# A transformer block on eight cores: weights laid out by the host, loads without waits, products kept in PSUM, a root in pointer-scalar steps, and keep-warm matmuls only at the start

## The chip, the cores and the metric

The kernel runs as one program on the 8 cores of one Trainium2 chip. Each core computes 8 of the 64 sequences, alone; the cores exchange nothing. The time is device microseconds of the slowest core, as the median of repeated runs; lower is better.

## The reference

One block of a conditioned transformer. x is (64, 64, 288): 64 sequences of 64 tokens with 288 channels. cond is (64, 288).

```python
ada = silu(c) @ W_ada + b_ada                 # 288 -> 6*288, one row per sequence
shift_msa, scale_msa, gate_msa, shift_mlp, scale_mlp, gate_mlp = split(ada, 6)
h = layernorm(x) * (1 + scale_msa) + shift_msa          # eps 1e-6
x = x + gate_msa * attention(h)      # 16 heads of 18; softmax(q k / sqrt(18)) v, then W_proj
h = layernorm(x) * (1 + scale_mlp) + shift_mlp
x = x + gate_mlp * (gelu(h @ W_fc1 + b_fc1) @ W_fc2 + b_fc2)    # 288 -> 1152 -> 288
```

## The kernel before, in words

A core has 512 tokens: four tiles of 128 tokens (two sequences each), in two halves of two tiles. The whole work is written out by hand as one order of instructions for each of the five engines, with counting semaphores between them; there is no loop that a planner orders.

TensorE's order (L993 to L1082) is: 5 dummy matmuls (`keep_warm`, L908, bf16, 128x512), three small transposes of the conditioning row, 10 more dummies, the first part of the ada product (L1018), the transposes of the first norm of half 0 (L830), 3 dummies, the q and k products of half 0 (L859), values (L895), scores (L927), the late part of the ada product (L904), and then the attention of four tiles, interleaved with q and k of half 1: scores, transposes of the probabilities (L937), weighed values (L950), transposes of the outputs (L962, L963), projection (L972). Each call of `scores`, `transpose_probs` and `weigh_values` begins with one dummy matmul (KEEP_WARM = 1, 20 of them). Then come the MLP products: up (L885), down (L988). The second norm's transposes of tiles 2 and 3 stand between `down(0)` and `down(1)`.

The big products are computed with split operands: every weight and every activation is a high part (float32r) and a low part (what is left), and three products are added (PASSES). 288 channels are two blocks of 128 and a rest of 32, which stands several times in one block. ScalarE makes the high parts of the weights (`split_hi`, L409), GpSimd the low parts (L356, L366), and of the MLP's first half also `g_lo` (L387) and x + gate * bias (`add_fc2_bias`, L379, L381). VectorE does the norms, the modulation (`modulate`, L604 and L607), the softmax's maximum and subtraction, the outputs, and both residual adds (`add_attention`, L674 and L676; `add_mlp`, L720 and L724). In each residual add the product is taken out of PSUM into `u_tmp` in SBUF, multiplied by the gate, and then added to x. 1/sqrt(var + eps) is computed by `statistics` (L555): a shift and a subtraction give a first guess, three Newton rounds of three operations follow (L573, L577, L581), over both tiles of a half at once, and in the attention over one tile with other work put between the steps. `sums(1)`, which waits for the second half of x, stands in VectorE's order ahead of the modulation of half 0 (L755).

The loads are issued by SyncE in one order (L277 to L329), each row block of a weight on its own, the rest of 32 rows four times over. Loads for the MLP wait until the stage that holds the attention's weights is free (L319), those of W_fc2 are issued by GpSimd between its subtractions (L371). The six ada rows of each sequence are stored to DRAM and read back spread over the partitions (L316). PSUM has a ring of three banks for the large products: a product may start when the bank's user three places earlier has been read (`RING_ORDER`, `released`, `claim`).

Of the kernel before, what the change touches and what calls it, by code (L numbers as in the profile page):

```python
# [22 lines left out]
P = 128  # L23
# [35 lines left out]
WARM_UP, WARM_UP_MORE, WARM_UP_LAST = 5, 10, 3  # L59
KEEP_WARM = 1  # L60
# [11 lines left out]
def block_program(nc, x, cond, w_qkv, b_qkv, w_proj, b_proj, w_fc1, b_fc1, w_fc2, b_fc2, w_ada, b_ada, out):  # L72
    x_t = x.rearrange("(t s) q c -> t (s q) c", s=2)
    out_t = out.rearrange("(t s) q c -> t (s q) c", s=2)
# [3 lines left out]
    with ExitStack() as ctx:  # L78
# [15 lines left out]
        bfc2_row = sb("bfc2_row", [P, C])  # L94
        ident = sb("ident", [P, P])
        fold = sb("fold", [P, L])

        cond_sb = sb("cond_sb", [B, C])
# [4 lines left out]
        wada = ada_space[0:KADA + 1, :].rearrange("p (k n) -> p k n", k=3)  # L103
# [5 lines left out]
        h = sb("h", [P, NT, 3 * P])  # L109
# [16 lines left out]
        ada_sb = sb("ada_sb", [P, C])  # L126
        table = sb("table", [1, 2])
        warm = sb("warm", [P, TOK], mybir.dt.bfloat16)

        mlp_stage = sb("mlp_stage", [P, 3, FF])  # L130
        qkv_stage = [mlp_stage[:, n, 0:3 * C] for n in range(3)]
        fc1_stage = [mlp_stage[:, n, :] for n in range(3)]
        fc2_stage = [mlp_stage[:, n, 0:FC // 3 * C] for n in range(3)]
        stats = sb("stats", [P, NT, 6])
        moments = sb("moments", [P, NT, 2])
        var_eps, newton, rstd = (sb(name, [P, NT]) for name in ("var_eps", "newton", "rstd"))
# [10 lines left out]
        s_cond, s_b_ada = sem("s_cond"), sem("s_b_ada")  # L147
        s_wada = [sem(f"s_wada{n}") for n in range(3)]
        s_x = [sem(f"s_x{g_}") for g_ in range(HALVES)]
        s_bias = sem("s_bias")  # L150
        s_qk_ld, s_v_ld = ([sem(f"s_{kind}_ld{n}") for n in range(3)] for kind in ("qk", "v"))
        s_proj_ld, s_proj_zero = sem("s_proj_ld"), sem("s_proj_zero")
# [8 lines left out]
        s_ident, s_zero, s_rest_zero, s_ones = sem("s_ident"), sem("s_zero"), sem("s_rest_zero"), sem("s_ones")  # L161
        s_fold = sem("s_fold")
        s_gap_zero = sem("s_gap_zero")


        s_cond_tr, s_mod_mm, s_mod_tr = sem("s_cond_tr"), sem("s_mod_mm"), sem("s_mod_tr")
# [5 lines left out]
        s_silu, s_cond_t, s_qk = sem("s_silu"), sem("s_cond_t"), sem("s_qk_read")  # L172
# [18 lines left out]
        def released(kind, *n):  # L191
# [3 lines left out]
            if kind == "fc2":  # L195
                return s_fc2, (n[0] + 1) * len(PARTS)
            if kind == "ada":
                return s_ada_row, 4
# [14 lines left out]
        def split_block(loaded, value, raw, hi, lo):  # L213
            splits.append((loaded, value, raw, hi, [(raw, hi, lo)]))
# [892 lines left out]
```

## Time and profile before

| | us |
|---|---|
| median of 3 runs | 116.24 (116.22 to 117.72) |
| the profiled execution, its own time | 117.12 |
| span of its slowest core (core 7), which the rows show | 115.3 |
| spans of the 8 cores | 112.3 to 115.3 |
| TensorE busy, core 7 | 98.9 (86%) |
| VectorE busy | 70.8 (61%) |
| ScalarE busy | 53.9 (47%) |
| GpSimd busy | 41.9 (36%) |

All times in rows are us from the start of the span, on the slowest core unless a core is named; 1.8 us of the profiled execution lie outside the span. PE is TensorE, PEld its weight loads, DVE VectorE, ACT ScalarE, POOL GpSimd, SP SyncE. PEclk is the granted clock as a share of full speed: 1.00 is 2.4 GHz, 0.50 is 1.2 GHz. Names are the program's with their numbers left out: `wfc` is wfc1 or wfc2.

### The profile page before, as it was taken

To read this page: it belongs to the slowest core of one execution; us is meant where nothing else is said; L and a number is where in the kernel's file an instruction comes from. 1 tells how busy PE (TensorE), PEld (TensorE's weight loads), DVE (VectorE), ACT (ScalarE), POOL (GpSimd) and SP (SyncE) were. 2 spreads that over 40 slices of the span, in tenths; PEclk is the share of its full clock that TensorE was granted. 3 is DMA by queue.
4 is the path that set the end of the run, shared out by engine and by line. 5 is a ranking of instruction groups with operands and counts; after the bars stand their busy time and mean duration, and the time that the engine had idled before them with its cause. 6 is when DMAs were issued, how large, how long until landed. Compare 5 with 4: busy or idle time off the path is not lost.

```text
span 115.3 us, 2453 instructions; the slowest of 8 cores (112.3 to 115.3 us)
## 1 busy us (share of the span) xinstructions
PE 98.9 (86%) x965; PEld 82.3 (71%) x965; DVE 70.8 (61%) x199; ACT 53.9 (47%) x111; POOL 41.9 (36%) x43
## 2 busy tenths in 40 slices
PE   4944838999999999999977939999999499999970
PEld 2314607998768898976853928586999399999960
DVE  5685089876392343038999999365999953542320
ACT  5000719057929285692094447145992113992000
POOL 7930351900000009288658000605588990000000
PEclk9999678599999999999999997699999998888887
DMA  1989996698300378995250000000000011000001
GB/s 37 222 198 265 242 225 156 199 315 144 114 6 13 85 200 218 198 213 143 83 159 0 0 0 0 0 6 0 0 0 3 0 57 51 0 0 0 22 29 51
DMA packets 6438, 10.53 MB, mean 91 GB/s; under 512 B 750, under 2 KB 4281, under 8 KB 6428
## 3 DMA queue, kind: packets, MB, share of 16 engines
q1 hardware_dynamic: 5996, 8.91, 30.7%
q0 software_dynamic: 432, 1.48, 6.6%
q8 instruction: 7, 0.11, 0.4%
q14 instruction: 3, 0.02, 0.1%
HBM read 9.76 MB, written 0.63 MB: 90 GB/s over the span
## 4 chain that ended last, share of the span: by engine, by line
PE 57%; DVE 22%; DMA 8%; issue 5%; SPq 3%; ACT 2%; DVEq 0%
PE ring L859 13%; PE ring L988 10%; PE ring L885 9%; DMA x_sb<-in_x 8%; PE ring L972 5%; PE score L927 5%; PE pv L950 3%; DVE rstd L581 3%; PE ring L895 2%; DVE newton L577 2%; DVE x L676 2%; DVE newton L573 2%; DVE probs L626 2%; DVE stats L553 2%; PE score L830 2%
## 5 line engine op out<-in xcount | busy, mean ns | idle before, releaser
L366 POOL TENSOR_TENSOR wfc<-mlp_stage,wfc 128x864 fp32r<-128x864 f32 (+2 forms) x6 | 13.9, 2317 | 34.3 <-ACT wfc L409 34.1
L859 PE MATMUL ring<-tok,wqkv 128*128 128x256 f32 x112 | 16.4, 306 | 2.4 <-ACT tok L432 2.4
L859 PEld LDWEIGHTS ring<-tok,wqkv 128*128 128x128 f32 x112 | 15.3, 208 | 4.0 <-issue 3.4
L885 PE MATMUL ring<-tok,wfc 128*128 128x256 f32 x126 | 16.6, 294 | 0.1
L885 PEld LDWEIGHTS ring<-tok,wfc 128*128 128x128 f32 x126 | 16.0, 203 | 0.7 <-ACT g L478 0.4
L988 PE MATMUL ring<-wfc,g_hi 128*128 128x288 f32 x72 | 15.3, 308 | 0.0
L988 PEld LDWEIGHTS ring<-wfc,g_hi 128*128 128x128 f32 x72 | 12.3, 204 | 0.0
L478 ACT ACTIVATE g<-ring,bfc 128x256 f32<-128x256 f32 x18 | 8.4, 468 | 7.3 <-PE ring L885 7.0
L911 PE MATMUL score<-warm 128*128 128x512 bf16 x26 | 9.9, 492 | 1.5 <-DVE warm L726 1.5
L988 PE MATMUL ring<-wfc,g_lo 128*128 128x288 f32 x36 | 11.0, 307 | 0.0
L451 ACT ACTIVATE probs<-probs 128x512 f32<-128x512 f32 x8 | 5.0, 629 | 10.2 <-DVE probs L626 10.1
L927 PEld LDWEIGHTS score<-qkt 18*64 18x64 f32 x256 | 8.1, 133 | 2.0 <-issue 2.0
L927 PE MATMUL score<-qkt 18*64 18x64 f32 x256 | 9.2, 220 | 0.0
L972 PE MATMUL ring<-wproj,ot 126*128 126x288 f32 (+1 forms) x24 | 8.3, 472 | 0.9 <-ACT ot L464 0.9
L387 POOL TENSOR_TENSOR g_lo<-g,g_hi 128x256 fp32r<-128x256 f32 x9 | 6.6, 736 | 6.6 <-ACT g_hi L483 6.4
L356 POOL TENSOR_TENSOR wqkv<-mlp_stage,wqkv 128x576 fp32r<-128x576 f32 (+1 forms) x4 | 4.2, 1054 | 10.4 <-ACT wqkv L409 10.1
L483 ACT ACTIVATE g_hi<-g 128x256 fp32r<-128x256 f32 x18 | 7.5, 418 | 0.6
L436 ACT ACTIVATE qkt<-ring 128x512 f32<-128x512 f32 x8 | 4.7, 595 | 6.0 <-PE ring L859 6.0
L619 DVE TENSOR_REDUCE row_max<-score 128x8 f32<-128x512 f32 x8 | 5.5, 686 | 3.0 <-PE score L927 3.0
L988 PEld LDWEIGHTS ring<-wfc,g_lo 128*128 128x128 f32 x36 | 7.3, 203 | 0.0
L972 PEld LDWEIGHTS ring<-wproj,ot 126*128 126x128 f32 (+1 forms) x24 | 4.4, 212 | 3.5 <-issue 1.8
L626 DVE TENSOR_TENSOR probs<-score,row_max 128x512 f32<-128x512 f32 x8 | 5.5, 690 | 2.2 <-PE pt L937 1.9
(113 smaller groups left out, 171.5 us busy)
## 6 DMA issues: line engine op xcount, KB each, us to landing
mlp_stage<-in_L_cond_W_fc POOLq DMA_DIRECT2D x3, 432.0 KB, 3.8
mlp_stage<-in_L_cond_W_fc SPq DMA_DIRECT2D x2, 576.0 KB, 4.7
ada_space<-ada_scratch SPq DMA_DIRECT2D x4, 288.0 KB, 9.3
ada_space<-ada_scratch SPq DMA_DIRECT2D x2, 576.0 KB, 10.1
ada_space<-in_L_cond_W_ada SPq DMA_DIRECT2D x1, 972.0 KB, 11.7
ada_space<-in_L_cond_W_ada SPq DMA_DIRECT2D x1, 648.0 KB, 8.0
x_sb<-in_x SPq DMA_DIRECT2D x2, 288.0 KB, 6.3
mlp_stage<-in_L_cond_W_qkv SPq DMA_DIRECT2D x2, 288.0 KB, 8.0
```

What stands on the lines that cost most here:

```text
L366: pool.tensor_tensor(lo, raw, hi, ALU.subtract).then_inc(s_w_lo, 1)
L387: pool.tensor_tensor(g_lo[:, c, :], g32[:, c % 2, :], g_hi[:, c, :], ALU.subtract).then_inc(s_g_lo[0], 1)
L478: nc.scalar.activation(g32[:, c % 2, :], bank("fc1", g_, c)[:, 0:HT], ACT.Gelu_apprx_tanh, bias=bfc1[:, c:c + 1]).then_inc(s_gelu, 1)
L483: nc.scalar.activation(g_hi[:, c, :], g32[:, c % 2, :], ACT.Copy).then_inc(s_g_hi, 1)
L619: v.tensor_reduce(row_max[:, b, :], score[b][:, :].rearrange("p (n k) -> p n k", k=L), AXIS_X, ALU.max).then_inc(s_max, 1)
L626: v.tensor_tensor(probs[:, 4 * b:4 * b + 4, :].rearrange("p c (s k) -> p c s k", s=2), score[b][:, :].rearrange("p (c s k) -> p c s k", s= ...
L859: last = mm(to[:, which * HT:(which + 1) * HT], wqkv[:, of_w, cols(which * GROUPS + n)], tok[:, of_tok, half(g_)], start=k == 0, stop=k == ...
L885: last = mm(to[:, 0:HT], wfc1[:, of_w, cols(n)], tok[:, of_tok, half(g_)], start=k == 0, stop=k == len(PASSES) - 1)
L911: mm(place[:, :], warm[:, 0:P], warm[:, :], start=True, stop=True)
L927: last = mm(score[b][odd * L:(odd + 1) * L, at:at + L], qkt[rows, c, 0, seq], qkt[rows, c, 1, seq], start=True, stop=True)
L972: last = mm(to[:, 0:C], ot[0:rows, t % 2, n, :], wproj[0:rows, n, :], start=n == 0, stop=n == 2)
L988: last = mm(to[:, 0:C], a[:, c, cols(t % TH)], wfc2[:, w, c, :], start=c == 0 and a is g_hi and w == 0, stop=c == FC - 1 and a is g_lo)
```

## The change

- The host lays out the weights as the kernel wants them: x with its tokens by partition, cond transposed, each weight as its blocks of 128 rows, the rest of 32 rows repeated and with its bias rows. Every load is then one copy, and the three transposes of the conditioning row and their read-out are gone.
- q/k, v and W_fc1 have stages of their own. The loads of W_fc1 and W_proj wait for nothing; those of W_fc2 go into the stages of q/k and v once these are split, and are issued by SyncE.
- ScalarE's `split_hi` calls for W_fc1 and W_fc2 stand earlier in its order.
- `add_attention` and `add_mlp` multiply in place in PSUM and add from there. A bank of the ring is released later for it: pr by `s_x2`, fc2 by `s_y`.
- b_fc2 is added by one more matmul at the head of each `down`; ScalarE and VectorE make its split, and ScalarE waits for the bias loads ahead of its first table change. GpSimd's `add_fc2_bias` is gone.
- The root: each step for each tile alone, as a tensor_scalar whose factors are per-partition scalars; a Newton round is two steps.
- `sums(1)` stands behind the low parts of half 0. The q/k weights are split in the order A, B, rest. The ada rows are read out by one operation instead of four.
- `down(1)` stands ahead of the transposes of tiles 2 and 3. `h` has two tiles instead of four, so a new tile waits for the transposes of the old one.
- 24 dummy matmuls at the start and 3 ahead of the first q and k product; none after that.

```diff
-WARM_UP, WARM_UP_MORE, WARM_UP_LAST = 5, 10, 3
-KEEP_WARM = 1
+WARM_UP, WARM_UP_LAST = 24, 3
...
             if kind == "fc2":
-                return s_fc2, (n[0] + 1) * len(PARTS)
+                return s_y, (n[0] + 1) * len(PARTS)
...
-            return {"v": s_v, "ot": s_ot, "pr": s_pr}[kind], n[0] + 1
+            return {"v": s_v, "ot": s_ot, "pr": s_x2}[kind], n[0] + 1
...
+            sp.dma_start(cond_t[0:KADA, :, :], cond).then_inc(s_cond, 16)
             load_x(0)
+            sp.dma_start(wada_first[KADA:KADA + 1, 2, :], b_ada[0:2 * C].unsqueeze(0)).then_inc(s_ada_first, 16)
+            sp.dma_start(wada_first[0:KADA, :, :], w_ada_first).then_inc(s_ada_first, 16)
+            for n in range(3):
+                sp.dma_start(qk_stage[:, n, :], w_qk[n]).then_inc(s_qk_ld[n], 16)
             load_x(1)
+            sp.dma_start(v_stage[:, :, :], w_v).then_inc(s_v_ld, 16)
+            sp.dma_start(wada_late[KADA:KADA + 1, 2, :], b_ada[2 * C:ADA].unsqueeze(0)).then_inc(s_ada_late, 16)
+            sp.dma_start(wada_late[0:KADA, :, :], w_ada_late).then_inc(s_ada_late, 16)
+            for n in range(3):
+                sp.dma_start(fc1_stage[:, n, :], w_fc1[n]).then_inc(s_fc1_ld[n], 16)
+            sp.dma_start(wproj[:, :, :], w_proj).then_inc(s_proj_ld, 16)
+            for n, chunks in enumerate(fc2_groups):
+                sp.wait_ge(s_w_lo, 2 if n < 2 else 4)
+                sp.wait_ge(s_qkv_lo, 1 if n < 2 else 2)
+                sp.dma_start(fc2_stage[n], w_fc2[:, chunks, :]).then_inc(s_fc2_ld[n], 16)
...
             for n in range(GROUPS):
                 take_qk(0, n)
+            act.wait_ge(s_bias, 16 * 2)
+            nc.scalar.activation(bfc2[:, :], bfc2_row[:, :], ACT.Copy).then_inc(s_bfc2, 1)
...
+            def statistics(which, tiles, k, between=()):
+                step, between = s_ln[which], list(between)
+                def of_each(operation):
+                    nonlocal k
+                    for t in tiles:
+                        operation(t, slice(t, t + 1)).then_inc(step, 1)
+                    k += len(tiles)
+                    if between:
+                        between.pop(0)()
+                    dve.wait_ge(step, k)
...
+                of_each(lambda t, at: v.tensor_scalar(minus_half[:, at], var_eps[:, at], -0.5, None, ALU.mult))
+                for _ in range(NEWTON):
+                    of_each(lambda t, at: v.tensor_scalar(newton[:, at], rstd[:, at], rstd[:, at], minus_half[:, at], ALU.mult, ALU.mult))
+                    of_each(lambda t, at: v.tensor_scalar(rstd[:, at], newton[:, at], 1.5, rstd[:, at], ALU.add, ALU.mult))
...
-                v.tensor_tensor(u_tmp[:, t % 2, :], bank("pr", t)[:, 0:C], gate_a[:, t, :], ALU.mult).then_inc(s_pr, 1)
+                u = bank("pr", t)[:, 0:C]
+                v.tensor_tensor(u, u, gate_a[:, t, :], ALU.mult).then_inc(s_pr, 1)
                 dve.wait_ge(s_pr, t + 1)
-                v.tensor_tensor(x2[:, t, :], x_sb[:, t, :], u_tmp[:, t % 2, :], ALU.add).then_inc(s_x2, 1)
+                v.tensor_tensor(x2[:, t, :], x_sb[:, t, :], u, ALU.add).then_inc(s_x2, 1)
...
-                keep_warm(score[b], KEEP_WARM)
...
-                keep_warm(pt_ps[b], KEEP_WARM)
...
-                keep_warm(pv_ps, KEEP_WARM)
...
+                mm(to[:, 0:C], ones[:, :], bfc2[:, :], start=True, stop=False)
...
             down(0)
+            down(1)
             transpose_second_norm(2)
             transpose_second_norm(3)
-            down(1)
             up(1, 0, FC)
```

## Rows read from the trace of the kernel before

**Rows 1.** The first line of the page.
```profile
span 115.3 us, 2453 instructions; the slowest of 8 cores (112.3 to 115.3 us)
```

**Rows 2.** Windows by stage: length, then busy us (instructions) of each engine, clock, DMA.
```profile
10.20:17.50 7.30, 4.88 (x47) 3.17 (x48) 2.74 (x11) 2.82 (x8) 2.62 (x2) 0.77 1.07 243
...
17.50:29.70 12.20, 11.61 (x77) 10.88 (x77) 9.48 (x33) 7.24 (x18) 3.31 (x4) 0.86 0.81 204
29.70:53.70 24.00, 24.00 (x351) 19.69 (x350) 10.03 (x21) 15.05 (x28) 7.31 (x5) 1.00 0.56 127
53.70:69.00 15.30, 11.86 (x172) 8.98 (x173) 14.56 (x38) 7.05 (x13) 6.93 (x4) 1.00 0.19 59
...
75.80:91.30 15.50, 13.80 (x100) 12.51 (x101) 13.48 (x30) 8.24 (x20) 9.75 (x13) 1.00 0.01 2
```

**Rows 3.** The chain that ended last: start, us, what.
```profile
29.56 0.23 PE score L911
...
33.84 1.88 PE ring L859 x14
...
50.44 0.32 PE score L911
```

**Rows 4.** Timeline of the head: start, us, engine, line, operation, [idle before <-releaser].
```profile
12.64 1.54 PE L830 MATMUL ring<-ident,h 128*128 128x128 f32 x6
...
13.42 2.77 POOL L356 TENSOR_TENSOR wqkv<-mlp_stage,wqkv 128x576 fp32r<-128x576 f32 x2 [6.52 <-ACT wqkv L409]
...
14.77 0.82 DVE L553 BATCH_NORM_STATS2 stats<-x_sb 128x6 f32<-128x288 f32 x2 [4.34 <-DMA x_sb<-in_x]
...
15.92 0.42 DVE L604 TENSOR_TENSOR probs<-ring,mod_t 128x256 f32<-128x256 f32 x1
...
17.51 0.95 PE L859 MATMUL ring<-tok,wqkv 128*128 128x256 f32 x6 [2.04 <-ACT tok L432]
...
18.79 7.79 PE L859 MATMUL ring<-tok,wqkv 128*128 128x256 f32 x50 [0.33 <-ACT tok L432]
```

**Rows 5.** Timeline of VectorE and GpSimd, 53 to 66 us.
```profile
54.22 1.94 DVE L676 TENSOR_TENSOR x<-x_sb,u_tmp 128x288 f32<-128x288 f32 x1
...
59.05 4.16 POOL L366 TENSOR_TENSOR wfc<-mlp_stage,wfc 128x864 fp32r<-128x864 f32 x2 [2.13 <-ACT wfc L409]
...
59.34 1.73 DVE L577 SCALAR_TENSOR_TENSOR newton<-newton,var_eps 128x1 f32<-128x1 f32 x1
...
61.59 1.63 DVE L581 SCALAR_TENSOR_TENSOR rstd<-newton,rstd 128x1 f32<-128x1 f32 x1
...
64.47 0.15 DVE L577 SCALAR_TENSOR_TENSOR newton<-newton,var_eps 128x1 f32<-128x1 f32 x1
...
65.91 0.46 DVE L676 TENSOR_TENSOR x<-x_sb,u_tmp 128x288 f32<-128x288 f32 x1
```

**Rows 6.** The projection of tile 1: core 4, with its window, and core 7.
```profile
59.66 3.52 PE L972 MATMUL ring<-wproj,ot 126*128 126x288 f32 x6 [0.95 <-ACT ot L464]
...
61.00:62.00 1.00, 1.00 (x3) 0.24 (x2) 1.00 (x2) 0.00 (x0) 0.60 (x1) 0.50 0.00 0
...
61.27 1.89 PE L972 MATMUL ring<-wproj,ot 126*128 126x288 f32 x6 [0.95 <-ACT ot L464]
```

**Rows 7.** Timeline of the turn between the MLP's halves.
```profile
91.27 0.52 PE L830 MATMUL score<-ident,h 128*128 128x128 f32 x3 [1.61 <-DVE h L695]
...
91.71 0.60 ACT L468 ACTIVATE tok<-score 128x512 fp32r<-128x512 f32 x1 [4.59 <-PE score L830]
...
92.81 0.68 DVE L707 TENSOR_TENSOR tok<-score,tok 128x512 fp32r<-128x512 f32 x1
```

**Rows 8.** DMA issues: out<-in, queue, count, KB each, median us to landing.
```profile
ada_space<-ada_scratch SPq DMA_DIRECT2D x4, 288.0 KB, 9.3
...
bfc_row<-in_L_cond_b_fc POOLq DMA_DIRECT2D x1, 144.0 KB, 7.7
```

**Rows 9.** Timeline of VectorE: one step of the first root.
```profile
5.34 1.59 DVE L565 TENSOR_SCALAR var_eps<-moments 128x2 f32<-128x2 f32 x1
```

More of the change, by code:

```diff
@@ L10 @@
 from contextlib import ExitStack
-from itertools import islice
 import concourse.bass as bass
@@ L263, in _ @@
         def _(sp):
-            w_ada_v = w_ada.rearrange("(k p) n -> p k n", k=3)
-            def load_ada(part, done):
-                sp.dma_start(wada[0:KADA, :, part], w_ada_v[:, :, part]).then_inc(done, 16)
-            def load_rest(place, w, done):
-                for r in range(REP):
-                    sp.dma_start(place[r * REM:(r + 1) * REM], w[2 * P:C, :]).then_inc(done, 16)
             def load_x(g_):
                 tiles = slice(g_ * TH, (g_ + 1) * TH)
-                sp.dma_start(x_sb[:, tiles, :], x_t[tiles].rearrange("t p c -> p t c")).then_inc(s_x[g_], 16)
@@ L413, in ada_rows @@
                 act.wait_ge(ready["ada"], 1)
-                for j in range(4):
-                    rows = slice(j * GAP, j * GAP + B)
-                    nc.scalar.activation(ada_sb[rows, :], bank("ada")[rows, 0:C], ACT.Identity,
-                                         bias=1.0 if j == 2 else 0.0).then_inc(s_ada_row, 1)
+                act.wait_ge(s_plus, 4)
+                nc.scalar.activation(ada_sb[0:3 * GAP + B, :], bank("ada")[0:3 * GAP + B, 0:C], ACT.Identity,
+                                     bias=plus_one[0:3 * GAP + B, :]).then_inc(s_ada_row, 1)
             def modulate_rest():
@@ L751, in _ @@
             sums(0)
-            steps = statistics(0, 0, TH, 0)
+            steps = statistics(0, range(TH), 0)
             normalise(0)
             normalise(1)
-            sums(1)
             dve.wait_ge(s_mod_tr, 1)
@@ L801, in _ @@
             ln2_sums(3)
-            statistics(1, TH, TH, steps)
+            statistics(1, range(TH, NT), steps)
             ln2(2)
@@ L994, in _ @@
             keep_warm(score[0], WARM_UP)
-            pe.wait_ge(s_ident, 1)
-            pe.wait_ge(s_silu, 1)
-            for k in range(3):
-                last = nc.tensor.transpose(pt_ps[0][0:KADA, k * B:(k + 1) * B], cond_sb[:, k * KADA:(k + 1) * KADA], ident[0:B, 0:B])
-            last.then_inc(s_cond_tr, 1)
-            keep_warm(score[0], WARM_UP_MORE)
             pe.wait_ge(s_cond_t, 1)
             pe.wait_ge(s_ones, 3)
-            pe.wait_ge(s_b_ada, 16)
-            pe.wait_ge(s_wada[0], 16)
+            pe.wait_ge(s_ada_first, 32)
+            pe.wait_ge(s_ident, 1)
             for first, count in ((0, 4), (4, 2)):
@@ L1096 @@
     maps, args = [{} for _ in range(CORES)], []
-    for name in NAMES:
-        a = np.ascontiguousarray(inputs[name])
-        parts = np.split(a, CORES) if name in BY_SEQUENCE else [a] * CORES
+    for name, a in laid_out(*(np.asarray(inputs[name]) for name in NAMES)).items():
+        parts = a if name in BY_SEQUENCE else [a] * CORES
         for m, part in zip(maps, parts):
```

279 lines of the change are left out of this document (124 added, 155 removed).

## The prediction

> **What bounds the kernel now.** I read the page's first line, then the windows by stage, the chain that ended last, and the timeline of each place where the chain changes engine. The profiled execution took 117.12 us, of which core 7's span is 115.3 [rows 1]; the sum is made against 117.12, and as the median of the runs is 0.88 lower, that is taken off at the end.
>
> The windows [rows 2] show four kinds of stage. In the head TensorE waits (4.88 busy of 7.30) and its clock is granted at 0.77 and then 0.86. From 29.7 to 53.7 TensorE is busy all 24.00 us: it is the bound. From 53.7 to 69.0 VectorE is busy for 14.56 of 15.30 and TensorE for 11.86: VectorE is the bound. The MLP, from 75.8 on, is TensorE again (13.80 of 15.50), with one hole.
>
> **The head.** Half 0's modulation starts at 15.92, though the norm's transposes began at 12.64, right behind those that bring scale and shift [rows 4]. What held VectorE is `sums(1)`: it waited 4.34 us for the second half of x, until 14.77 [rows 4]. With `sums(1)` behind the low parts that wait is gone. Next late is: the four small read-outs of scale and shift 12.75 to 13.15, the product with the scale 13.2 to 13.6 (0.42), and then the add of the shift, which has two SBUF inputs. GpSimd's two subtractions (2.77 together) now start at about 12.7 instead of 13.42, since block A is split first, and the first lasts until about 14.1. If the add is held by it (see the root below), it ends at 14.5 instead of 16.8. ScalarE's copy follows, and TensorE starts q and k at about 15.0 instead of 17.51. It then waits for the chain of five more VectorE steps and five ScalarE steps as before; the last of the first 14 matmuls comes at about 18.2, and 42 follow at 1.88/14 = 0.134 us (the pace at full clock, [rows 3]), which ends at 23.9. Before it ended at 18.79 + 7.79 = 26.58 [rows 4]; 50 x 0.134 would be 6.7, so 1.1 of it was low clock. The 9 more dummies at the start, run at full clock, reach up to about 8.6 and shorten the idle stretch ahead of the first ada product; the later gap shrinks from 3 us to about 1. Head: 26.6 - 23.9 = 2.7 gained; between 1.0 (GpSimd holds VectorE twice more, and the clock falls all the same) and 3.2.
>
> The second half's norm moves with it: I get its sums at 17.95, behind the last low part, and its end at about 23.9 (0.82 for the sums [rows 4], 3.0 for the root, 0.8 for the two steps put into it, 1.3 to normalise), just when TensorE asks for it. The slack here is nil, and the cover of the longer two-tile root (below) ends here.
>
> **The dummies.** On the chain 11 of the 20 keep-warm matmuls stand between 29.56 and 50.76, at 0.21 to 0.32 us each, the first and the last of them in [rows 3]; their sum is 2.86. TensorE is the bound there, so all of it comes back as long as the others keep up. I followed each: the nearest is the projection of tile 0, whose `take_ot` now stands behind one early split (0.9 us); it has some 0.8 us left. ScalarE has 15.05 busy in that stage, loses 1.2 (the four ada read-outs become one) and gets the three W_fc2 splits (2.7): 16.5 in 21 us. Gain 2.9, between 1.5 (ScalarE late once or twice) and 3.2.
>
> **VectorE's stage.** Three instructions there last many times what the same line takes elsewhere: L676 1.94 (0.46 at 65.91), L577 1.73 (0.15 at 64.47), L581 1.63 [rows 5]. Each has two SBUF inputs, and each ends when one of GpSimd's subtractions ends (59.05 for 4.16 is two of 2.08, ending at 61.1 and 63.2). Reads of PSUM in between are not held. The change removes the cause three times over: the add of L676 takes one input from PSUM; the Newton steps have one tensor input; and GpSimd's subtractions go earlier, because ScalarE's splits do (my walk has its last one at about 49 to 51, ahead of the root). Excess 1.48 + 1.58 + 1.48 = 4.5. The one-tile root has 11 steps instead of 13: two times two steps at 0.15 [rows 5] and some 0.04 between them, most of it beside other work, so 0.4 of 0.8. Two dummies on the path (0.3 + 0.2) go: 0.5. Sum 5.4. Next late is VectorE itself still, then the pair projection and weighed values on TensorE; from 51.84 to the start of the up product at 75.89 this leaves 24.05 - 5.4 = 18.7. Between 2.5 (one of GpSimd's operations still meets the add, TensorE next) and 6.5.
>
> The Trainium skill speaks against one part of this. In "SBUF — State Buffer", section "Who interferes with whom", a tensor_scalar that runs in a two-port mode locks GpSimd out or is itself locked out, whatever its second operand is. The trace shows such a case: tensor_scalar L565 on 128x2 in SBUF took 1.59 us while GpSimd cleared v [rows 9]. By "VectorE: DVE Perf Modes", section "Mode 2×_2P", that mode wants an outermost dimension that can be halved, or an equal odd one. All steps of the new root are tensor_scalar, now on 128x1. If they can be held as L565 was, a root that meets GpSimd pays up to one of its operations more; this is rival 3.
>
> **Two-tile roots** get longer: 11 steps of two instructions, which I put at 0.27 (one of 0.15, the second begun a little later), are 3.0 against 13 of 0.2. The first is covered by the ada load (it ended 0.7 us early), the third by the new order of `down(1)`; the second costs up to 0.3, inside the head's range.
>
> **The MLP.** Before, TensorE waited 1.61 for VectorE's h between the two `down` [rows 7]. With `down(1)` moved up it doesn't, as 3.7 us of products cover it, the more so as GpSimd's eight bias operations no longer hold VectorE. But the transposes now stand right ahead of the up product: that waits for ScalarE's 0.60 and, two passes later, for VectorE's 0.68 [rows 7], of which I count 0.9 open. The bias adds four matmuls, 4 x 0.13 = 0.5. Later release of banks: up to 0.2. Net gain 1.6 - 0.9 - 0.5 - 0.2 = 0.0, between -0.7 and 0.8.
>
> **New waits.** ScalarE waits for both bias loads ahead of its table change. Before, the second took 7.7 us to land [rows 8], as 128 rows; now it is 2 rows, its issue ends at about 20.5 to 21, and ScalarE arrives at about 24.6. If it takes as long as before it lands at 28: `take_v`, the low parts of half 1 and VectorE's first softmax queue behind it, and the q and k product of half 1 is late by 1 to 2. If small loads land in 3 us, nothing. I take 0.3, nearer to nothing, since it moves a sixtieth of the bytes of that row. SyncE waits for splits ahead of W_fc2 only, at about 17 and 22 us; behind it stand the four ada stores, ready at about 31. All loads ahead of them are some 7.5 MB, at 204 to 243 GB/s [rows 2] done by 32 to 37.
>
> **Clock without dummies.** Even with them the clock fell to 0.50, on core 4 from 58.8 to 69.0 after scores and transposes with little between: the projection took 3.52 against 1.89 [rows 6]. So a low us costs about 0.46 us of TensorE's work. Without them I expect one such stretch more or a longer one, mostly where VectorE is the bound: 0.6, between 0 and 5.
>
> **Sum.** 117.12 - 2.7 - 2.9 - 5.4 - 0.0 + 0.3 + 0.6 = 106.9; less 0.9 for the median: 106.0.
>
> **The rivals.**
> 1. *The clock stays low through the attention.* For it: the fall on core 4 in spite of dummies, and that the dummies are what goes. Against it: in the TensorE-bound stage q, k and v products stand between the scores, and the clock was 1.00 over that stage [rows 2]. From the first score (about 27) to the up product (about 64) some 32 us of TensorE's work: at 0.46 each, 15 more: 121. It decides from 27 low us on in TensorE-bound stretches (106.0 + 12.6 = 118.6, 2% over before). Chance 0.05.
> 2. *The spread comes late.* The six reads of the gates and shifts (2.3 MB) queue behind all loads. gate_a was there 9.3 us after its issue [rows 8]; if the stores get through only at 37 it lands at about 46 to 49, and `add_attention(0)` asks at about 48; mod_b follows. Price 0 to 4: 108. Chance 0.12.
> 3. *The root is still held by GpSimd* or GpSimd's work isn't early enough: one or two operations of 2.0 on VectorE's path: 109. Chance 0.12.
> 4. *The bias wait is as long as before*: 108. Chance 0.08.
> 5. *Several low-clock stretches*: 10 low us more where TensorE is bound, 111. Chance 0.06.
> 6. *The stages don't add*: each gain is swallowed by the next engine, within 2% of before. Against it: the stalls were on the chain. Chance 0.04.
>
> The forecast itself (104 to 108) has 0.53. The range goes from 102 (all terms at their good ends but one) to 110.5; what is left outside is rivals 1 and 6, most of 5, and some 0.05 below. Faster by over 2%, about what a measurement of this kernel can tell from no change: 0.91; within: 0.04; slower: 0.05.
>
> **What would show it.** In the profile after: the sums of the second half (L553) behind the low parts of the first, and q and k starting near 15.0; no DVE instruction of 1.6 us or more where GpSimd works; the first up product near 64 to 65; no wait of over 1 us before L830 at the turn, but one of about 0.7 before the up product; PEclk at 1.00 through the stage of scores and products. It is wrong if the clock there is 0.5 for over 10 us, if ScalarE idles on the bias load, or if `add_attention(0)` waits for gate_a.

## The result and the profile after

The changed kernel took 106.53 us in the median (105.28 to 112.38, 4 runs) against 116.91 (116.22 to 117.72, 4 runs) for the kernel before beside it: a ratio of 0.9042, 95% interval 0.8893 to 0.9191. The profiled execution took 105.28, against 117.12. Disturbed executions are left out of the ratios, and of the profiled execution of the kernel before cores 6 and 7 were disturbed, with a granted clock of 0.81 for 18 us from 96 us on, which puts 0.4 into the last difference of the table below. Single executions of the changed kernel and its relatives scatter by several us, so small differences are read below from the starts of stages in the profiled executions, over all eight cores.

The first lines of the page after:

```profile
span 103.5 us, 2432 instructions; the slowest of 8 cores (102.5 to 103.5 us)
...
PE 91.7 (89%) x955; PEld 77.7 (75%) x955; DVE 65.4 (63%) x223; ACT 52.7 (51%) x108; POOL 32.7 (32%) x33
...
PEclk9999999998599999999999999999999999999999
```

The windows by stage of the kernel after, on core 7 as in [rows 2]; columns as there. The bounds are this kernel's: ada product to q and k; to the first score; 22 us of scores and products; two parts of VectorE's stage; up products:

```profile
9.50:14.50 5.00, 3.55 (x48) 2.45 (x48) 4.43 (x17) 2.83 (x8) 2.15 (x2) 1.00 1.14 304
14.50:27.70 13.20, 10.86 (x76) 9.32 (x76) 11.66 (x43) 7.57 (x18) 3.28 (x5) 1.00 0.97 302
27.70:49.70 22.00, 22.00 (x370) 19.22 (x371) 11.17 (x24) 16.36 (x29) 11.62 (x5) 1.00 0.58 127
49.70:59.40 9.70, 9.14 (x141) 7.48 (x137) 8.71 (x28) 4.80 (x10) 2.38 (x2) 1.00 0.01 2
59.40:65.50 6.10, 5.02 (x56) 3.79 (x56) 5.59 (x22) 3.49 (x7) 0.00 (x0) 1.00 0.00 0
65.50:82.00 16.50, 16.50 (x127) 15.58 (x126) 11.45 (x40) 8.09 (x19) 6.97 (x9) 1.00 0.03 10
```

TensorE is busy in 22.00 of 22.00 and later 16.50 of 16.50 us. What is idle lies in the first two windows (3.55 of 5.00, 10.86 of 13.20) and in VectorE's stage (14.16 of 15.80). GpSimd's work now lies in the third window (11.62, against 7.31 before), and the clock column, 0.77 and 0.86 in the head before, is 1.00 in every row. That is core 7 alone: ahead of the first score five of the eight cores still had 3.4 us or more at half clock, core 0 from 25.0 on, where the page's clock line dips; before, all eight had.

This table cuts the program at four events; it gives the mean over the eight cores, in us, of starts read in the timelines, and the range over the cores where it tells something. "Low" counts the cores with a stretch granted 0.50 (1.2 GHz, against 2.4 at 1.00) between the first projection and the first up product.

| kernel | first score | to first projection | to first up product | low | to last down product |
|---|---|---|---|---|---|
| before | 28.92 | 22.04 | 24.72 (24.1 to 25.7) | 8 | 34.21 (33.8 to 35.5) |
| after | 27.90 | 19.45 (19.2 to 20.2) | 18.56 (18.5 to 18.6) | 0 | 33.36 |
| difference | -1.02 | -2.59 | -6.16 | | -0.85 |

The head, core 7 of the kernel after, timeline; it answers to [rows 4]:

```profile
12.20 2.77 POOL L323 TENSOR_TENSOR wqkv<-qk_stage,wqkv 128x576 fp32r<-128x576 f32 x2 [5.04 <-ACT wqkv L351]
...
12.95 0.85 DVE L548 TENSOR_TENSOR probs<-probs,mod_t 128x256 f32<-128x256 f32 x1
...
14.50 1.31 PE L808 MATMUL ring<-tok,wqkv 128*128 128x256 f32 x6 [1.07 <-ACT tok L373]
...
17.86 0.82 DVE L497 BATCH_NORM_STATS2 stats<-x_sb 128x6 f32<-128x288 f32 x2
...
17.89 5.32 PE L808 MATMUL ring<-tok,wqkv 128*128 128x256 f32 x44 [0.42 <-DVE tok L554]
...
20.91 0.46 DVE L521 TENSOR_SCALAR newton<-rstd,minus_half 128x1 f32<-128x1 f32 x2
21.40 0.34 DVE L522 TENSOR_SCALAR rstd<-newton,rstd 128x1 f32<-128x1 f32 x2
21.77 0.45 DVE L521 TENSOR_SCALAR newton<-rstd,minus_half 128x1 f32<-128x1 f32 x2
...
24.33 0.30 PE L779 MATMUL ring<-ident,h 128*128 128x128 f32 x1 [1.13 <-DVE h L533]
```

Half 0's part came as forecast: the second half's sums (L497) stand behind the low parts and wait for nothing, and q and k start at 14.50. The add of the shift (L548) beside GpSimd takes 0.85 instead of 0.41. But a Newton step over two tiles takes 0.86 (20.91 to 21.77), and TensorE, done with q and k at 23.2, waits until 24.33 for the second half's h.

VectorE and GpSimd where [rows 5] stood, core 7 after:

```profile
45.90 4.17 POOL L332 TENSOR_TENSOR wfc<-qk_stage,wfc 128x864 fp32r<-128x864 f32 x2
...
49.43 0.45 DVE L616 TENSOR_TENSOR x<-x_sb,ring 128x288 f32<-128x288 f32 x1
...
50.22 2.01 POOL L332 TENSOR_TENSOR wfc<-v_stage,wfc 128x864 fp32r<-128x864 f32 x1
...
55.45 0.27 DVE L521 TENSOR_SCALAR newton<-rstd,minus_half 128x1 f32<-128x1 f32 x1
55.76 0.21 DVE L522 TENSOR_SCALAR rstd<-newton,rstd 128x1 f32<-128x1 f32 x1
56.01 0.27 DVE L521 TENSOR_SCALAR newton<-rstd,minus_half 128x1 f32<-128x1 f32 x1
```

GpSimd is through at 52.23, before the Newton steps. A step pair takes 0.56 (55.45 to 56.01); in the kernel before three steps took 0.58 on the same core, so the one-tile root got no shorter.

The turn in the MLP and ScalarE's bias work, core 0 after; the first three answer to [rows 7]:

```profile
83.10 0.82 PE L779 MATMUL score<-ident,h 128*128 128x128 f32 x6
84.58 4.12 PE L834 MATMUL ring<-tok,wfc 128*128 128x256 f32 x28 [0.67 <-ACT tok L409]
```

```profile
84.47 0.69 DVE L649 TENSOR_TENSOR tok<-score,tok 128x512 fp32r<-128x512 f32 x1 [3.92 <-ACT tok L409]
```

```profile
25.28 0.44 ACT L435 ACTIVATE bfc<-bfc_row 128x288 fp32r<-128x288 f32 x1 [2.39 <-DMA bfc_row<-in_b_fc]
25.74 1.28 ACT L437 ACT_TABLE_LOAD   x1
```

### The profile page after: what moved, and what is told of

The parts are those of the page before. It is cut to its first block, busy times and chain, and to the rows that moved or that the text cites. A ratio compares the mean times of both kernels' runs of the same rounds, so it can differ in the third digit from the quotient of the medians.

```text
span 103.5 us, 2432 instructions; the slowest of 8 cores (102.5 to 103.5 us)
## 1 busy us (share of the span) xinstructions
PE 91.7 (89%) x955; PEld 77.7 (75%) x955; DVE 65.4 (63%) x223; ACT 52.7 (51%) x108; POOL 32.7 (32%) x33
## 4 chain that ended last, share of the span: by engine, by line
PE 61%; DVE 23%; DMA 7%; issue 3%; ACT 1%; SPq 1%; DVEq 0%
PE ring L937 14%; PE ring L834 13%; PE score L875 8%; PE ring L808 7%; DMA ada_space<-in_w_ada_first 7%; PE ring L844 4%; PE ring L918 3%; PE pt L884 3%; DVE newton L521 3%; DVE rstd L522 2%; PE pv L896 2%; DVE tok L554 2%; DVE wqkv L493 2%; PE ring L853 2%; PE pv L960 1%
## 5 line engine op out<-in xcount | busy, mean ns | idle before, releaser
L808 PE MATMUL ring<-tok,wqkv 128*128 128x256 f32 x112 | 15.2, 286 | 1.6 <-ACT tok L373 1.4
L834 PE MATMUL ring<-tok,wfc 128*128 128x256 f32 x126 | 15.8, 283 | 0.8 <-ACT tok L409 0.7
L834 PEld LDWEIGHTS ring<-tok,wfc 128*128 128x128 f32 x126 | 14.9, 189 | 1.7 <-issue 1.3
L808 PEld LDWEIGHTS ring<-tok,wqkv 128*128 128x128 f32 x112 | 13.5, 188 | 3.4 <-issue 2.0
L937 PE MATMUL ring<-wfc,g_hi 128*128 128x288 f32 x72 | 14.4, 294 | 0.0
L332 POOL TENSOR_TENSOR wfc<-fc_stage,wfc 128x1152 fp32r<-128x1152 f32 (+1 forms) x3 | 8.0, 2652 | 18.8 <-ACT wfc L351 18.8
L337 POOL TENSOR_TENSOR g_lo<-g,g_hi 128x256 fp32r<-128x256 f32 x9 | 7.0, 778 | 18.5 <-ACT g_hi L424 18.3
L937 PEld LDWEIGHTS ring<-wfc,g_hi 128*128 128x128 f32 x72 | 11.5, 188 | 0.0
L937 PE MATMUL ring<-wfc,g_lo 128*128 128x288 f32 x36 | 10.6, 294 | 0.0
L860 PE MATMUL score<-warm 128*128 128x512 bf16 x27 | 7.6, 445 | 1.5 <-DVE warm L667 1.5
L860 PEld LDWEIGHTS score<-warm 128*128 128x128 bf16 x27 | 2.9, 112 | 5.3 <-issue 1.9
L760 DVE TENSOR_TENSOR g_lo<-g,g_hi 128x256 fp32r<-128x256 f32 x9 | 3.8, 426 | 3.9 <-ACT g_hi L424 3.9
```

The costliest lines, as they stand in the source:

```text
L332: pool.tensor_tensor(lo, raw, hi, ALU.subtract).then_inc(s_w_lo, 1)
L337: pool.tensor_tensor(g_lo[:, c, :], g32[:, c % 2, :], g_hi[:, c, :], ALU.subtract).then_inc(s_g_lo[0], 1)
L808: last = mm(to[:, which * HT:(which + 1) * HT], wqkv[:, of_w, cols(which * GROUPS + n)], tok[:, of_tok, half(g_)], start=k == 0, stop=k == ...
L834: last = mm(to[:, 0:HT], wfc1[:, of_w, cols(n)], tok[:, of_tok, half(g_)], start=k == 0, stop=k == len(PASSES) - 1)
L860: mm(place[:, :], warm[:, 0:P], warm[:, :], start=True, stop=True)
L937: last = mm(to[:, 0:C], a[:, c, cols(t % TH)], wfc2[:, w, c, :], start=False, stop=c == FC - 1 and a is g_lo)
```

## The experiments

**1. The kernel before without its dummies.**

```
-KEEP_WARM = 1
+KEEP_WARM = 0
```

> The kernel before with its 20 keep-warm matmuls of the attention left out (KEEP_WARM = 0) and nothing else. Theory (the dummies are plain work on TensorE's path, and the clock does not need them): from the first score to the first projection 22.0 -> 19.2 us on every core, the end 2.5 to 3.4 us earlier than the kernel before (ratio 0.971 to 0.979), the granted clock 1.00 through that stage, and no more low-clock time than before between the first projection and the up product. Rival A (they hold the clock up): the stage has a low-clock stretch of 3 us or more on most cores and ends less than 1.5 us earlier; ratio 0.99 to 1.02. Rival B (they were hidden behind ScalarE or VectorE): the stage stays at 21 us or more with the clock at 1.00, ratio above 0.99.

Measured: 112.63 us (111.94 to 113.01), ratio 0.9694 (0.961 to 0.9779). First score to first projection went from 22.04 to 19.57, with the clock at 1.00 there. In VectorE's stage all eight cores still had a low stretch, now 10.2 us or more on every one: 10.7 in the mean, against 6.8 with dummies. So the dummies were plain work in the first stage. In the second they prevented no low stretch, but the expectation of no more low time than before missed; whether it is longer for want of the dummies, or because what TensorE waits for in that stage had changed too, is not shown.

**2. The changed kernel with the dummies.**

```
 scores:            +keep_warm(score[b], 1)
 transpose_probs:   +keep_warm(pt_ps[b], 1)
 weigh_values:      +keep_warm(pv_ps, 1)
```

> The changed kernel with one keep-warm matmul put back ahead of each group of scores, transposes and weighed values (20 in all). Theory: first score to first projection 19.3 -> 22.0 us, and the end 2.7 to 3.4 us later than the changed kernel (109.0 to 109.5 where that takes 106). Rival (ScalarE, with its early splits, sets this stage's pace by now): 19.3 -> below 20.5, end at most 1.3 us later. On the clock: if the dummies themselves bring the clock down (every core of the kernel before had a low stretch between 58 and 75, none of the changed one has), a low stretch comes back there on most cores; if it was the long waits on VectorE that did it, none comes back.

Measured: 109.95 us (109.14 to 110.44), ratio 0.9463 (0.937 to 0.9556). To first projection 21.91, which is 2.5 more than 19.45; to the up product 19.64 on every core, 1.1 more than 18.56; no low stretch there on any core. So the dummies did not bring the clock down either.

**3. ScalarE's splits late again.**

```
             take_pt(1, 1)
-            split_hi(FC1_SPLIT, FC1_SPLIT + 1)
+            split_hi(QKV_SPLIT + 1, QKV_SPLIT + 2)
 ...
             exp(2, 0)
-            split_hi(FC1_SPLIT + 2, ALL_SPLIT)
             exp(2, 1)
+            split_hi(FC1_SPLIT, FC1_SPLIT + 2)
             take_pt(2, 0)
```

> The changed kernel with ScalarE's six splits of the MLP weights at their late places of the kernel before, so that GpSimd's subtractions run beside VectorE's one-tile roots again; the pointer-scalar root and the products in PSUM stay. Theory A (the forms alone end the stalls: no step of the root has two SBUF tensor inputs): no step of the root above 0.6 us, first projection to up product within 0.6 us of 18.6, end within 0.8 us of the changed kernel, unless TensorE waits for the last low part ahead of the up or down products. Theory B (a tensor_scalar is held just the same, rival 3 of the prediction; the early splits did it): one to three instructions of VectorE of 1.4 to 2.1 us there, stage 20.5 to 23 us, end 1.5 to 4.5 us later (107.5 to 110).

Measured: 110.18 us (109.21 to 113.39), ratio 0.9462 (0.9358 to 0.9566). Neither account was whole. GpSimd's subtractions ran beside the root, and nothing was held (no instruction of VectorE lasted until one of GpSimd's ended), but the stage took 21.2 to 22.7. Core 0, timeline:

```profile
52.28 1.72 ACT L351 ACTIVATE wfc<-qk_stage 128x864 fp32r<-128x864 f32 x2
53.91 1.06 ACT L398 ACTIVATE probs_t<-pt 128x512 f32<-128x512 f32 x2
54.86 0.49 ACT L405 ACTIVATE ot<-ring 128x384 f32<-128x384 f32 x1
...
55.49 3.52 PE L917 MATMUL ring<-wproj,ot 126*128 126x288 f32 x6 [1.33 <-ACT ot L405]
```

```profile
53.27 4.17 POOL L332 TENSOR_TENSOR wfc<-qk_stage,wfc 128x864 fp32r<-128x864 f32 x2 [2.48 <-ACT wfc L351]
```

```profile
54.82 0.14 DVE L516 TENSOR_SCALAR rstd<-shifted 128x1 int32<-128x1 int32 x1
...
55.72 0.27 DVE L520 TENSOR_SCALAR newton<-rstd,minus_half 128x1 f32<-128x1 f32 x1
56.03 0.21 DVE L521 TENSOR_SCALAR rstd<-newton,rstd 128x1 f32<-128x1 f32 x1
```

The root's steps take 0.14 to 0.27 beside GpSimd, as they do without it. ScalarE's two W_fc2 splits (1.72) stand ahead of the copies of the probabilities and of `ot`, TensorE waits 1.33 for those, and runs at half clock from there: 3.52 for a projection that takes 1.89. Six cores had 10.2 us low and took 22.5 to 22.7; two had 6.8 and took 21.2. So a low us costs about (22.7 - 21.2)/3.4 = 0.44. If all of them cost as much, 10.2 cost 4.5, more than the 4.1 that the stage grew, and nothing is left here for the wait itself. The same wait, 0.95, stands in [rows 6].

**4. All three guards undone.** Experiment 3's edit, with the old root and `add_attention`'s product in SBUF.

```
+            u = u_tmp[:, t % 2, :]
+            v.tensor_tensor(u, bank("pr", t)[:, 0:C], gate_a[:, t, :], ALU.mult)
```

> The changed kernel with all three guards of VectorE's stage undone at once: late splits, the two-tile form of the root with tensor_tensor and scalar_tensor_tensor steps, and add_attention's product in SBUF. Theory (GpSimd held three instructions of VectorE, 4.5 us): instructions of 1.6 to 2 us come back (add_attention's add, one or two steps of the root), first projection to up product back from 18.6 to 22.5 to 23.6 us, end 3.9 to 5.0 us later (110 to 111). Rival (the stalls came from the W_fc2 loads or from SBUF traffic of DMAs, which are early in this kernel too): none comes back, the stage stays below 20 us and the end below 107.5.

Measured: 109.5 us (109.36 to 109.75), ratio 0.9436 (0.935 to 0.9523). The stage took 21.2 to 23.5. Three held instructions of core 0, timeline:

```profile
49.87 1.52 DVE L625 TENSOR_TENSOR x<-x_sb,u_tmp 128x288 f32<-128x288 f32 x1
...
54.58 1.72 DVE L523 SCALAR_TENSOR_TENSOR newton<-newton,var_eps 128x1 f32<-128x1 f32 x1
...
56.82 1.64 DVE L527 SCALAR_TENSOR_TENSOR rstd<-newton,rstd 128x1 f32<-128x1 f32 x1
```

They are back, as the theory wants, and yet the stage took 22.45 in the mean, against 22.30 in experiment 3 without them. So the 4.5 us that I had put on them did not stand on the path as such. Both totals are near each other for a second reason: the old root is the faster one in the head. Here is what follows the second half's root on core 7, first in this run, where the sums start at 18.02, then in the changed kernel, where they start at 17.86:

```profile
22.45 0.41 DVE L539 TENSOR_SCALAR h<-x_sb,moments,rstd 128x256 f32<-128x256 f32 x1
```

```profile
23.49 0.41 DVE L532 TENSOR_SCALAR h<-x_sb,moments,rstd 128x256 f32<-128x256 f32 x1
```

The old two-tile root gets there 1.2 us faster. In the mean of the cores the first score came at 26.63 here and at 26.82 in experiment 5, which has the old root too, against 27.90, and the first projection 0.7 earlier in both. No experiment gives the changed kernel the old root in the head alone.

**5. The held instructions alone.** Early splits, old root, product in SBUF; GpSimd is made late by a wait.

```
+                if n == FC1_SPLIT:
+                    pool.wait_ge(s_exp, 6)
+                if n == FC1_SPLIT + 2:
+                    pool.wait_ge(s_t2_hi, 1)
```

> The stalls without the late splits: the changed kernel with the old root (tensor_tensor and scalar_tensor_tensor steps) and the attention product in SBUF, ScalarE's splits at their new early places, but GpSimd told to wait with its W_fc2 subtractions until exp(2, 1) is done (the third until the second norm's copy), so that they meet VectorE's root. The last runs left two causes of the 5.5 us: the held instructions, or ScalarE's two late W_fc2 splits, behind which TensorE waited 1.3 us and then ran at 1.2 GHz for 6.8 to 10.2 us. If the stalls are the cause (the prediction): two or three instructions of 1.6 us or more, first projection to up product at 21.5 us or more, against 18.6. If the late splits with the low clock are: the same held instructions but no low clock on most cores, and the stage between 18.8 and 20.5 us.

Measured: 110.87 us (110.61 to 111.64), ratio 0.9485 (0.9402 to 0.9568). Core 0, VectorE and then TensorE:

```profile
52.08 1.69 DVE L524 TENSOR_TENSOR newton<-rstd 128x1 f32<-128x1 f32 x1
...
54.29 1.64 DVE L528 SCALAR_TENSOR_TENSOR newton<-newton,var_eps 128x1 f32<-128x1 f32 x1
```

```profile
62.37 0.45 PE L922 MATMUL ring<-ident,o_sb 128*128 128x128 f32 x1 [3.07 <-DVE o_sb L613]
```

The two held steps make TensorE wait 3.07 for the outputs of pair 2, where it waits 0.97 on core 0 of the changed kernel. The stage took 21.6 to 24.1, and every core had a low stretch. On seven cores the clock fell inside that wait or up to 1.2 us behind it. On core 2 it fell at 53.1, with no wait ahead of it, as its windows up to the fall and behind it show:

```profile
46.10:53.10 7.00, 6.92 (x120) 5.54 (x117) 6.11 (x13) 3.54 (x6) 1.72 (x1) 1.00 0.26 55
53.10:63.30 10.20, 10.20 (x61) 7.95 (x63) 9.73 (x34) 3.28 (x6) 2.29 (x2) 0.50 0.01 2
```

So the held instructions alone lengthen the stage, and a low stretch came with them on every core; but a wait of TensorE is not what every fall needs.

**6. Two splits late, alone.**

```
             exp(2, 0)
             exp(2, 1)
+            split_hi(FC1_SPLIT + 1, ALL_SPLIT)
             take_pt(2, 0)
```

> The changed kernel with only the last two W_fc2 splits of ScalarE moved, to between exp(2, 1) and the copy of the transposed probabilities of pair 2 (1.8 us of ScalarE there; everything else as changed). If the late splits are the cause: TensorE waits 1 to 1.6 us ahead of the second projection, the clock falls to 1.2 GHz behind that on most cores for 3.4 to 10.2 us, and first projection to up product is 20.5 to 22.8 us against 18.6, with no instruction of VectorE held. If the stalls are what cost: TensorE's wait is there, but the stage is at most 1 us longer (below 19.7 us), clock 1.00.

Measured: TensorE waited 1.33, no instruction of VectorE was held, all eight cores had a low stretch and the stage took 21.2 to 22.7. The total (112.96, 109.06 to 114.52, 6 runs) scatters too widely for a ratio. The windows of core 0, cut at the bounds of the low stretch:

```profile
46.70:54.40 7.70, 6.90 (x119) 5.49 (x116) 6.52 (x16) 3.85 (x7) 2.62 (x2) 1.00 0.27 58
54.40:64.60 10.20, 9.67 (x58) 7.81 (x59) 7.74 (x30) 3.42 (x8) 2.32 (x2) 0.50 0.00 0
64.60:69.30 4.70, 4.60 (x54) 3.50 (x53) 2.01 (x8) 2.79 (x7) 0.00 (x0) 0.99 0.00 0
```

At 0.50 TensorE is busy 9.67 of 10.20 and VectorE 7.74: the low clock has made TensorE the bound of what is VectorE's stage. So the late splits alone are enough for a low stretch and a longer stage.

**7. The kernel before, with that one line moved.**

```
             exp(2, 1)
-            split_hi(FC1_SPLIT, FC1_SPLIT + 2)
             take_pt(2, 0)
 ...
             exp(3, 1)
+            split_hi(FC1_SPLIT, FC1_SPLIT + 2)
             take_v(3)
```

> The kernel before with one line moved: ScalarE's two W_fc2 splits (1.7 us) go from ahead of the copies of the transposed probabilities of pair 2 to behind exp(3, 1), where ScalarE waits anyway. Dummies, old root and the rest stay. If the late splits with the low clock behind them are the larger cause: TensorE's wait of 0.95 us ahead of the second projection is gone, the low stretch between 58 and 75 us is shorter by 3.4 us or more on most cores, and the end is 1.5 to 4 us earlier (ratio 0.965 to 0.987). If the held instructions are: the stage from first projection to up product stays within 0.8 us of 24.1, as GpSimd's two subtractions then meet the second root instead of the first; ratio 0.993 to 1.005.

Measured: its four executions (114.24 to 117.63, beside 116.32 to 118.48) do not settle the total. In the profiled one the wait of 0.95 is gone; three cores had no low stretch, three had 3.4 us, two still 10.2 (3.8 in the mean, against 6.8; it was to be shorter on most cores and was so on four); the stage took 21.7 to 24.0, mean 22.86 against 24.72. On core 1, which had none, the whole stage in one window, and what VectorE and TensorE still show there:

```profile
51.40:73.00 21.60, 18.89 (x236) 13.86 (x234) 18.90 (x55) 11.02 (x19) 10.20 (x7) 1.00 0.20 55
```

```profile
53.80 1.94 DVE L676 TENSOR_TENSOR x<-x_sb,u_tmp 128x288 f32<-128x288 f32 x1
65.65 1.61 DVE L581 SCALAR_TENSOR_TENSOR rstd<-newton,rstd 128x1 f32<-128x1 f32 x1
```

This gives the price of the held instructions at full clock: 21.67 here, with dummies and two held ones, against 19.64 in experiment 2, with dummies and none: 2.0 us. It is a difference between two kernels that differ in more than that. But TensorE is busy for about as long in both (18.89 here, 18.86 in that stage of experiment 2 on core 7), and here it waits 2.14 for the outputs of pair 2, where it waits 0.33 there.

The kernel before has that wait as well. On cores 0, 2, 3, 5 and 7 its low stretch starts at or up to 1.4 us behind this wait, not at the 0.95 of [rows 6]; on core 7 it starts at 70.4:

```profile
68.98 0.30 PE L962 MATMUL ring<-ident,o_sb 128*128 128x128 f32 x1 [2.00 <-DVE o_sb L660]
```

Only on cores 1, 4 and 6 does it start at the 0.95. And the same 2.14 stands on the three cores of this experiment that had no low stretch.

**8. The second half's sums early again.**

```
             normalise(1)
+            sums(1)
```

> The changed kernel with the sums of the second half of x back ahead of the first half's modulation. x arrives about 13.5 us after the start there, against 14.8 before, since fewer loads are issued ahead of it. Theory of the prediction (this wait held the head): VectorE waits 1.3 to 2 us for x, q and k start 2.0 to 2.6 us later, the first score 1.3 to 2.4 us later, and so the end. Rival (the second half's norm on VectorE is what the first score waits for, and it ends at the same time either way): q and k start later but the first score and the end move by less than 0.8 us.

Measured: 106.94 us (106.22 to 115.0), ratio 0.9139 (0.9046 to 0.9231). The rival holds. VectorE waited 2.11 for x on core 0 and q and k start at 16.53 in the mean, 1.9 later; but the first score comes at 28.24, only 0.3 later. x itself arrives earlier than before (core 0):

```profile
12.82 0.82 DVE L497 BATCH_NORM_STATS2 stats<-x_sb 128x6 f32<-128x288 f32 x2 [2.11 <-DMA x_sb<-in_x]
```

**9. The old order at the turn.**

```
             down(0)
-            down(1)
             transpose_second_norm(2)
             transpose_second_norm(3)
+            down(1)
```

> The changed kernel with the second half's norm transposes back between down(0) and down(1). In the changed kernel VectorE has the last h ready at 79.1 us on core 0 and down(0) ends at 79.5, so the wait of 1.61 us that stood there before is gone whatever the order. Theory A (this reading): TensorE waits under 0.3 us ahead of the transposes, the 0.67 us wait ahead of the up product goes as well because down(1) covers the copies, and first up to last down product is 0.5 to 1.3 us shorter than 33.4. Theory B (the prediction's account, +1.6 -0.9): the wait comes back and the stretch is 0.4 to 1.0 us longer.

Measured: first up to last down product 31.87 against 33.36, 1.5 shorter, and so on every core (31.8 to 32.3). The fastest execution took 103.68, the median was 107.94 (4 runs, up to 112.33), too wide a scatter for a ratio. No wait ahead of the transposes, none ahead of the up products (core 0):

```profile
78.84 0.82 PE L779 MATMUL score<-ident,h 128*128 128x128 f32 x6
...
83.20 4.03 PE L834 MATMUL ring<-tok,wfc 128*128 128x256 f32 x34
```

Behind 83.20 thirty-four up products take 4.03, where in the changed kernel twenty-eight took 4.12.

**10. The turn inside down(1).** Transposes ahead of its last nine weight products; the down products in `pt_ps[0]` and `pv_ps`.

```
+            down(1, 6, lambda: (transpose_second_norm(2), transpose_second_norm(3)))
```

> The changed kernel with the second half's norm transposes put inside down(1), ahead of its last 9 of 27 weight products, and the down products in two PSUM banks of their own (free since the attention), so that the up products wait neither for the copies nor for add_mlp. Theory: the 0.67 us wait, the one for t2_lo and the one for add_mlp(1) go; first up to last down product 1.2 to 2.0 us shorter than 33.4; end 104 to 104.5. Rival (the up products then wait for gelu or for GpSimd's and VectorE's low parts, which run at the same pace): shorter by less than 0.7 us.

Measured: 105.4 us (104.36 to 111.61), ratio 0.8938 (0.8869 to 0.9007); first up to last down product 32.02, 1.3 shorter. It is about what the old order gives by itself; the banks of their own added nothing that shows.

**11. Values ahead of the second half's transposes.**

```
             q_and_k(0, [3])
+            values(0)
             transpose_first_norm(1)
-            values(0)
             values(1)
```

ScalarE's two bias lines and VectorE's one go behind the first softmax.

> The changed kernel with values(0) ahead of the second half's norm transposes, and with ScalarE's wait for the bias and its two operations moved behind the first softmax. Theory (TensorE's gap of 1.7 to 2.0 us behind q and k is the second half's norm on VectorE, and seven products fit into it): the gap is filled, the first score starts 1.4 to 2.0 us earlier (26.0 to 26.5 in the mean of the cores against 27.9), the end with it (about 103.5 to 104.5 against 105.3 to 106.9); no core has the low stretch at 25 that core 0 had. Rival (VectorE and ScalarE set the time of the second half's q and k anyway): the first score is earlier but first score to first projection grows from 19.3 to 20.5 or more, and the end gains less than 0.7.

Measured: the first score at 27.55, 0.35 earlier; to first projection 19.44, unchanged. `values(0)` was to fill a gap of 1.7 to 2.0 and takes 1.09, and the last transposes now wait for its copy, which stands behind the table load (core 3):

```profile
23.20 1.09 PE L844 MATMUL ring<-wqkv,tok 128*128 128x288 f32 x7
24.55 0.30 PE L779 MATMUL ring<-ident,h 128*128 128x128 f32 x1 [0.26 <-DVE h L533]
...
26.30 0.44 PE L779 MATMUL ring<-ident,h 128*128 128x128 f32 x2 [0.69 <-ACT v L385]
```

The expectation of 1.4 to 2.0 missed. The total (108.05, 105.13 to 114.07) says no more. That the first stage did not get shorter also shows that the bias wait had cost nothing there; ahead of the first score it cost at most these 0.35.

**12. Both together.** Experiments 10 and 11 in one kernel.

> Both of the last two together: values(0) ahead of the second half's transposes with the bias work later, and the MLP's turn inside down(1) with banks of its own. If the gains add (TensorE is the bound in both places): 2.6 to 3.8 us below the changed kernel, 101.8 to 103.5 us, and 0.875 to 0.89 of the kernel before. If only one holds: 103.5 to 104.8. Rival (a low-clock stretch moves in, as without the gap the activity ahead of the scores differs): 105 or more.

Measured: 106.33 us (103.99 to 111.45, 6 runs), again without a ratio; the 101.8 to 103.5 expected missed. The turn kept its gain (32.04), the head showed none (first score 28.70). In the profiled execution a low stretch stands on core 4 from 30.8 on, for 6.8 us, and its first stage took 22.35, which is the sign that the rival named; what brought it is not shown. It is not shown to beat experiment 10, which is the best ratio measured; its interval overlaps the changed kernel's.

## Why the prediction was right or wrong

The forecast of 106.0 stands against 106.53. Its terms add to -10.1 (the sum comes to 107.0, not to the 106.9 written there); the four differences of the table add to -10.6. The terms did less well than the sum: of the six one was right, one had nearly the right size with the wrong parts, and four missed, partly against each other. That the sum came so near is in part luck.

- **Dummies, -2.9.** Right: -2.59 in the table, 2.5 by each of experiments 1 and 2.
- **VectorE's stage, -5.4.** The size held (core 7: 24.12 to 18.56, so -5.56; mean -6.16), the composition did not. I put 4.5 on held instructions, 0.4 on a shorter root and 0.5 on dummies. By subtraction between kernels the 5.56 of core 7 divides so: 0.9 for moving ScalarE's two late splits (to 23.24, core 7 of experiment 7, with 3.4 us low in both), 1.6 for the 3.4 low us (to 21.67, core 1 there, so 0.46 each), 2.0 for the held instructions (to 19.64, experiment 2), 1.1 for the dummies (to 18.56). The root gave nothing here. The first step is not the splits alone, as two instructions are held in experiment 7 where three were. The step that failed is taking the excess of a held instruction as path time: I summed 1.48 + 1.58 + 1.48 on VectorE, though TensorE had work of its own meanwhile (18.89 busy of 21.60 in experiment 7). And I read the 0.95 in [rows 6] only as a row on the projection, and had no term for the late splits, nor for the low stretch that the kernel before had on every core.
- **Clock, +0.6.** Wrong in sign. I expected one more low stretch without dummies. The stage had one on all 40 cores of the five kernels with the late splits ahead of `take_pt(2, 0)`, two of these kernels without dummies or held instructions; on 5 of 56 in the seven kernels with early splits and nothing held. So what the change took away is low stretches, and dummies had no part in whether one came. How the falls come about stays open. On those 5 cores, as on core 2 of experiment 5 and on two cores of experiment 7, TensorE had no wait of over 0.5 us in that stage ahead of the fall; and the waits of 0.97 in the changed kernel and of 2.14 on three cores of experiment 7 were followed by none.
- **Head, -2.7.** Oversized: q and k started at 14.65 in the mean, as forecast near 15.0, but the first score moved by 1.0 only (core 7: 2.0). I had written the slack of the second half's norm as nil, and its end as 23.9; it ended at 24.8 on core 7, as two tiles per Newton iteration take 0.86 where I had put 2 x 0.27. Of the 1.0, moving the sums gave 0.3 (experiment 8); the rest is in place with the sums early, beside a load of x that lands sooner. The new root, which I had counted as costing up to 0.3 here, costs more: with the old one the first score came 1.1 to 1.3 earlier and the first projection 0.7 (experiments 4 and 5).
- **MLP turn, 0.0.** Wrong about the move: the hole of 1.61 went without it, since VectorE came earlier (h ready at 79.1, `down(0)` done at 79.5 on core 0). Moving `down(1)` up then opened the wait of 0.67 and more behind it, and costs 1.5 (experiment 9). The stretch still got 0.4 shorter where the clock was whole in both (33.8 to 33.4), so my net was near by luck: the gain of 1.6 that I gave to the move was there without it, and the move lost about as much.
- **New waits, +0.3.** ScalarE idled 2.39 for the bias load, which took 5.9 us to land. That was one of the signs I had named as showing the forecast wrong; it cost at most 0.35 (experiment 11).
- **Rivals.** `add_attention(0)` did not wait for gate_a. A root held by GpSimd (rival 3): not seen; beside GpSimd's 4.17 its steps took 0.14 to 0.27 (experiment 3), where L565 on 128x2 had taken 1.59 [rows 9]. The Trainium skill's condition in "VectorE: DVE Perf Modes", section "Mode 2×_2P", that the outermost dimension can be split over two ports, agrees with both rows, as one element has nothing to split. By the Trainium skill's "SBUF — State Buffer", section "Who interferes with whom", a VectorE instruction with two SBUF inputs contends with GpSimd's reads; the trace agrees, with 1.69 and 1.64 in experiment 5 where such steps took 0.16 before.

## What to carry to other kernels

Ahead of a stretch at half clock, look for a wait of the tensor engine, on every core, and ask which engine's side work stands ahead of the copy it waits for: moving 1.7 us of ScalarE's work took 1.9 off a stage in the mean (experiment 7), though the wait it removed was 0.95. It won't explain every fall. A stall on one engine is path time only for what TensorE then idles: count the wait there, not the excess of the instruction. When one edit rewrites a step in two places, look at both: the new root gained nothing in VectorE's stage and lost in the head. And when an edit speeds up a stage, look again at each reordering meant for a hole behind it, for the hole may be gone and the reordering now cost.

## What the hardware showed that I had not expected

- A `tensor_scalar` step on 128x1 took 0.14 with immediates and 0.27 or 0.21 with pointer scalars, so two pointer-scalar steps (0.56 with what lies between) are no faster than three old ones (0.58); over two tiles they took 0.86, where the old three take 0.58 too.
- A wait of TensorE of about 1 us, after a stretch where it was busy 6.90 of 7.70, preceded 10.2 us at 1.2 GHz (experiment 6); keep-warm matmuls between the scores did not prevent a fall in the kernel before. But such a stretch also came behind one where TensorE was busy 6.92 of 7.00 (experiment 5, core 2), and a wait of 2.14 stood without one (experiment 7, core 1).
- A load of 2 rows (2.2 KB) took 5.9 us to land while DMA moved some 300 GB/s, where the 128 rows before (144 KB) took 7.7 [rows 8].
